# Tokenizer and attention share their two blocks, their set-up stands in the first one, and the experts add into the output with a bounded scatter

### Which function is being tuned?

```python
# x (16, 4000) -> 16 sequences of 250 tokens of width 256
h = tok(x)      # patches of 16: silu([patch, 1s] @ W_h.T + b_h) @ W_o.T + b_o + [patch, 1s] @ W_r.T + b_r
h = h + attn(layernorm(h))    # low-rank q and kv (64), 16 heads of 16, causal softmax, @ W_o
h = h + ffn(layernorm(h))     # router picks 2 of 8 experts for every token
def ffn(x):
    out = 0
    for e in range(8):        # w1: 256 x 1024, w2: 1024 x 256
        y = gelu(x @ w1[e] + b1[e]) @ w2[e] + b2[e]
        out = out + gates[..., e:e + 1] * y      # the gate is 0 for experts that were not picked
    return out
```

### Which lines change?

The tokenizer's set-up and attention's set-up run in one block, one after the other on each engine. Its 16 sequences run at the head of attention's main block, and the first steps of attention (layer norms, transposes and the low-rank projection of sequences 0 and 1) stand between the last pairs. The tokenizer's tiles lie in a part of `ws` that the experts' weights fill later. `b1` is loaded as rows and transposed on PE, where eight transfers of single elements brought it before. Attention's residual sum is stored to `out` and the experts add into `out`; rows behind the 4,000 tokens are left out by a bound, and the copy at the end is gone.

```diff
-        tokenizer(env, ctx)
+        env["tok"] = tokenizer(env)
 # tokenizer: tiles in a part of ws; bodies become functions
+    room = ws[:, :, :, :, :, :, :].rearrange("p e c w d s n -> p (e c w d s n)")
+    at = [10 * 8 * 512]
-                    for e in range(E):
-                        act.dma_start(b1s[:, e, :], b1[e, :].rearrange("(c p) -> p c", p=128)).then_inc(b1_in, 16)
+        sp.dma_start(b1_rows[:, :], b1.rearrange("e (c p) -> (e c) p", p=128)).then_inc(b1_in, 16)
+        pe.wait_ge(b1_in, 16)
+        pe.transpose(ps[:, 7, 0:E * FC], b1_rows[:, :], ident[0:E * FC, 0:E * FC]).then_inc(b1_ps, 1)
+        act.wait_ge(b1_ps, 1)
+        act.copy(b1s[:, :, :].rearrange("p e c -> p (e c)"), ps[:, 7, 0:E * FC])
 # attention, first block
         with nc.Block() as block:
             @block.sync
             def _(sp):
+                tok["prepare_sync"](sp)
                 for k, w in enumerate((W_uq, W_uk, W_uv)):
...
-                load_ln(sp, 0)
...
-                load_res(sp, 0)
                 sp.wait_ge(masks_made, 1)
                 for m in (*unit.values(), *mask["q"], *mask["k"]):
                     sp.dma_start(m[LOW:128, :, :], m[0:LOW, :, :]).then_inc(masks_copied, 16)
+                sp.wait_ge(tok["zero_out"], 16)
                 sp.wait_ge(ccol_in, 64)
                 sp.wait_ge(masks_copied, 16 * 6)
...
+                tok["prepare_scalar"](act)      # ahead of ACT's own set-up
+                tok["prepare_gpsimd"](pool)     # ahead of POOL's own
+                tok["prepare_vector"](dve)      # behind DVE's memsets
+                tok["prepare_tensor"](pe)
 # attention, main block, sync
-                    sp.dma_start(seq_rows(b), h_new[:, :, :]).then_inc(h_kept, 16)
+                    sp.dma_start(out_rows[bass.ds(b * S, S), :].rearrange("(t p) d -> p t d", p=TT), h_new[:, :, :]).then_inc(h_kept, 16)
+                tokens(0)
+                sp.wait_ge(h_stored[0], 16)
+                load_ln(sp, 0)
+                load_res(sp, 0)
+                with sp.Fori(1, 5) as e:
+                    tokens(e)
+                sp.wait_ge(h_stored[1], 16)
                 ahead(-1)
+                for e in range(5, E):
+                    tokens(e)
+                for u in range(2):
+                    sp.wait_ge(h_stored[u], 16 * E)
                 ahead(0)
 # scalar
+                tokens(0, True)
+                with act.Fori(1, 5) as e:
+                    tokens(e)
                 ln1(0)
+                tokens(5)
+                tokens(6, only=(0,))
                 copy_turned(xt_ps, 0, xnt, xn_turned)
+                tokens(6, only=(1,))
                 ln1(1)
+                tokens(7, only=(0,))
                 round_c(0)
+                tokens(7, only=(1,))
                 copy_turned(xt_ps, 1, xnt, xn_turned)
 # vector
+                tokens(0, True)
+                for k in range(2):
+                    for r in COPIES:
+                        dve.tensor_tensor(wul[k][0:LOW, :, :, r, :], ..., ALU.subtract)   # from the first block
+                with dve.Fori(1, 4) as e:
+                    tokens(e)
                 ln1_stats(0)
+                tokens(4)
+                tokens(5)
                 dve.wait_ge(xn_ready, 1)
                 ln1_stats(1)
+                tokens(6)
                 split_c(0)
+                tokens(7)
 # tensor
+                hidden(0, 0)
+                tokens(0, True, False)
+                with pe.Fori(1, 6) as e:
+                    tokens(e, False, False)
                 pe.wait_ge(xn_ready, 1)
                 turn(xn, xt_ps)
+                tokens(6, False, False)
                 pe.wait_ge(xn_turned, 1)
                 pe.wait_ge(proj_in, 16 * 7)
                 compress(0)
+                tokens(7, False, True)
                 pe.wait_ge(xn_ready, 2)
                 pe.wait_ge(c_split, 1)
                 turn(xn, xt_ps)
+                pe.wait_ge(up_low, 1)
                 project(0, 0)
...
+                pe.wait_ge(tok["h_ready"], 2 * E)
                 for b in range(5):
 # experts
-                sp.dma_start(out.rearrange("b s d -> (b s d)").rearrange("(q n) -> q n", q=128),
-                             acc[0:NTOK, :].rearrange("t d -> (t d)").rearrange("(q n) -> q n", q=128)
-                             ).then_inc(out_done, 16)
-                sp.wait_ge(out_done, 16)
...
-                            out=acc[:, :], out_offset=bass.IndirectOffsetOnAxis(ap=target[:, t:t + 1], axis=0),
-                            in_=yt[u][:, t, :], in_offset=None, compute_op=ALU.add).then_inc(y_added, 16)
+                            out=out_rows, out_offset=bass.IndirectOffsetOnAxis(ap=target[:, t:t + 1], axis=0),
+                            in_=yt[u][:, t, :], in_offset=None, compute_op=ALU.add,
+                            bounds_check=NTOK - 1, oob_is_err=False).then_inc(y_added, 16)
```

More of the change, by code:

```diff
@@ L88, in build, with tokenizer @@
         env = dict(locals())
-        tokenizer(env, ctx)
+        env["tok"] = tokenizer(env)
         attention(env)
         experts(env)
-def tokenizer(env, ctx):
+def tokenizer(env):
     nc, ps, ident, identb = env["nc"], env["ps"], env["ident"], env["identb"]
@@ L99, in tokenizer @@
     NJ = IC + DC
[L100 to L163, removed]
-                    for e in range(E):
-                        act.dma_start(b1s[:, e, :], b1[e, :].rearrange("(c p) -> p c", p=128)).then_inc(b1_in, 16)
[L167 to L232, removed]
-                    for u in range(2):
-                        sp.wait_ge(h_ready, 2 * e + u + 1)
-                        sp.dma_start(acc[bass.ds((2 * e + u) * S, S), :].rearrange("(t p) d -> p t d", p=TT),
-                                     hout[u][:, :, :]).then_inc(h_stored[u], 16)
-                with sp.Fori(0, E) as e:
-                    pair(e)
-                for u in range(2):
-                    sp.wait_ge(h_stored[u], 16 * E)
-                sp.wait_ge(b1_in, 16 * E)
-            @block.scalar
-            def _(act):
-                def pair(e, first):
-                    for u in range(2):
-                        act.wait_ge(hid_ps, 2 * e + u + 1)
-                        if not first:
-                            act.wait_ge(h_ps, 2 * e + u - 1)
-                        act.activation(hid[u][:, :, :].rearrange("p (k c) n -> p k (c n)", k=2),
-                                       ps[:, 2 * u:2 * u + 2, 0:2 * S], ACT.Silu).then_inc(hid_ready, 1)
-                pair(0, True)
-                with act.Fori(1, E) as e:
-                    pair(e, False)
-            @block.vector
-            def _(dve):
-                def pair(e, first):
-                    for u in range(2):
-                        dve.wait_ge(h_ps, 2 * e + u + 1)
-                        if not first:
-                            dve.wait_ge(h_stored[u], 16 * e)
-                        dve.tensor_copy(hout[u][:, :, :].rearrange("p t d -> p (t d)"),
-                                        ps[0:TT, 4 + u, :]).then_inc(h_ready, 1)
-                pair(0, True)
-                with dve.Fori(1, E) as e:
-                    pair(e, False)
-            @block.tensor
-            def _(pe):
-                def hidden(s, u):
-                    for c in range(IC):
-                        mm = pe.matmul(ps[:, 2 * u + c // 2, (c % 2) * S:(c % 2 + 1) * S],
-                                       wt[:, c * 128:(c + 1) * 128], xt[:, bass.ds(s * S, S)], start=True, stop=True)
-                    mm.then_inc(hid_ps, 1)
-                def output(s, u, first):
-                    if not first:
-                        pe.wait_ge(h_ready, s - 1)
-                    for t in range(2):
-                        o = ps[0:TT, 4 + u, t * D:(t + 1) * D]
-                        pe.matmul(o, xt[:, bass.ds(s * S + t * TT, TT)], wt[:, IC * 128:NJ * 128],
-                                  start=True, stop=False)
-                        if t == 0:
-                            pe.wait_ge(hid_ready, s + 1)
-                        for c in range(IC):
-                            mm = pe.matmul(o, hid[u][:, c, t * TT:(t + 1) * TT], wot[:, c, :],
-                                           start=False, stop=c == IC - 1)
-                    mm.then_inc(h_ps, 1)
-                def pair(e, first, last):
-                    hidden(2 * e + 1, 1)
-                    output(2 * e, 0, first)
-                    if not last:
-                        hidden(2 * e + 2, 0)
-                    output(2 * e + 1, 1, first)
-                hidden(0, 0)
-                pair(0, True, False)
-                with pe.Fori(1, E - 1) as e:
-                    pair(e, False, False)
-                pair(E - 1, False, True)
@@ new lines, in tokenizer, with sb @@
+    ws = env["ws"]
+    room = ws[:, :, :, :, :, :, :].rearrange("p e c w d s n -> p (e c w d s n)")
+    at = [10 * 8 * 512]
+    def sb(name, shape, dt):
+        size = 2 if dt is F32 else 1
```

(224 more changed lines are left out.)

1 line of the change is left out of this document (added).

### Where does the old version spend its time?

The page is one execution under the profiler, slowest core; times in us unless marked ns, Lnnn a source line. Parts: engine busy times, 40 slices in busy tenths (PEclk is TensorE's granted clock), DMA queues, the critical chain, the costliest instruction groups (busy, mean ns, idle before and its releaser), DMA issues. The chain is left out here.

```text
span 1093.8 us, 28711 instructions
## 1 busy us (share of the span) xinstructions
PE 966.3 (88%) x9286; PEld 810.6 (74%) x9287; DVE 670.7 (61%) x1802; ACT 538.7 (49%) x1057; POOL 256.3 (23%) x299
## 2 busy tenths in 40 slices
PE   3992488999999999999997889999999999999990
PEld 3882366777777777777775678989898989898980
DVE  3112267788888888888885545555555555555550
ACT  2221267888877877878776132323232323232320
POOL 0002000022222122222222502423232323232322
PEclk9997579999999999999998899999999999999995
DMA  3122101222222223322222432323232323232316
GB/s 43 57 64 76 41 20 50 64 85 86 85 77 78 81 77 86 87 85 78 75 86 74 146 114 41 56 43 56 43 57 42 57 42 57 42 58 41 59 22 169
DMA packets 79652, 73.80 MB, mean 67 GB/s; under 512 B 27260, under 2 KB 71094, under 8 KB 79414
## 3 DMA queue, kind: packets, MB, share of 16 engines
q1 hardware_dynamic: 51286, 53.04, 17.5%
q0 software_dynamic: 19424, 19.01, 10.4%
q10 hardware_dynamic: 8896, 1.15, 0.7%
HBM read 43.08 MB, written 33.98 MB: 70 GB/s over the span
## 5 line engine op out<-in xcount | busy, mean ns | idle before, releaser
L1482 ACT ACTIVATE hg<-ps,b1s 128x256 f32<-128x256 f32 x312 | 122.2, 474 | 276.2 <-PE ps L1624 276.2
L1624 PE MATMUL ps<-xs,ws 128*128 128x256 bf16 x1872 | 210.6, 273 | 0.3 <-DVE xs L1513 0.3
L1639 PE MATMUL ps<-ws,hs 128*128 x1872 | 210.6, 273 | 0.0
L1624 PEld LDWEIGHTS ps<-xs,ws 128*128 x1872 | 183.1, 98 | 21.7 <-issue 0.5
L1639 PEld LDWEIGHTS ps<-ws,hs 128*128 128x128 bf16 x1872 | 183.2, 98 | 20.8
L1585 POOL DMA_INDIRECT acc<-yt,target x78 | 127.7, 1638 | 48.6 <-issue 48.6
L802 POOL TENSOR_TENSOR rstd<-var_e,minus_half 125x2 f32<-125x2 f32 x33 | 25.7, 778 | 379.6 <-DVE var_e L912 379.6
L661 ACT ACTIVATE p<-ps 125x752 f32<-125x752 f32 x128 | 102.1, 797 | 18.4 <-PE ps L1160 16.8
L1526 DVE CAST hs<-hg 128x1024 bf16<-128x1024 f32 x78 | 54.2, 695 | 81.3 <-ACT hg L1482 81.3
L1528 DVE TENSOR_TENSOR hs<-hg,hs 128x1024 bf16<-128x1024 f32 x78 | 95.6, 1225 | 2.7
L677 ACT ACTIVATE qs<-ps 2x500 fp32r<-2x500 f32 x128 | 74.1, 579 | 33.2 <-PE ps L1192 31.5
(11 more groups left out here) (215 smaller groups left out, 1594.4 us busy)
## 6 DMA issues: line engine op xcount, KB each, us to landing
wraw<-in_L_ffn_w SPq DMA_DIRECT2D x128, 128.0 KB
tile_in<-rows SPq DMA_DIRECT2D x39, 272.0 KB, 3.0
h_ln<-acc SPq DMA_DIRECT2D x17, 250.0 KB
acc<-hout SPq DMA_DIRECT2D x16, 250.0 KB
h_new<-acc SPq DMA_DIRECT2D x16, 250.0 KB
acc<-h_new SPq DMA_DIRECT2D x16, 250.0 KB
out<-acc SPq DMA_DIRECT2D x1, 4000.0 KB, 14.8
rows<-p SPq DMA_DIRECT2D x5, 272.0 KB
```

Of the source, the lines that this page charges most:

```text
L1482: ins = act.activation(hg[u][:, j, :], hidden(j), ACT.Gelu, bias=b1s[:, bass.ds(e, 1), j])
L1624: mm = pe.matmul(hidden(j), w, xs[u][:, c, xp, :], start=n == 0, stop=n == 3 * DC - 1)
L1639: mm = pe.matmul(ps[:, BY + u, t * D:(t + 1) * D], hs[u][:, j, hp, t * 128:(t + 1) * 128], w, start=j == 0 and hp == 0 and wp == 0, stop=j ...
```

### How long did it take before?

| what | value |
|---|---|
| median of 3 runs (lowest to highest) | 1096.87 us (1096.43 to 1097.65) |
| the profiled execution: time, span | 1095.72 us, 1093.8 us |
| PE busy | 966.3 us (88%) |
| DVE busy | 670.7 us (61%) |
| ACT busy | 538.7 us (49%) |
| POOL busy | 256.3 us (23%) |
| granted TensorE clock, mean of the span | 0.951 |

### Faster or slower?

The kernel now needs 4.6% less time.

| | before | changed |
|---|---|---|
| median of 4 runs (lowest to highest) | 1097.26 us (1096.43 to 1098.26) | 1046.34 us (1044.99 to 1047.64) |
| ratio, 95% interval | | 0.9535 [0.9519, 0.9552] |
| the profiled execution: time, span | 1095.72, 1093.8 us | 1047.64, 1045.9 us |
| first token matmul | 20.8 us | 26.3 us |
| last token matmul ends | 89.8 us | 98.2 us |

The kernel is 50.9 us faster. The two profiled spans differ by 47.9 us, and the lower rows show where: 29.3 us are won by the first projection, 1.9 more by the first matmul of the experts, nothing in the experts' stage (31.2 us ahead at its start, 31.1 at its last matmul), and 16.8 us behind it.

The account below looks back on a forecast made before the run. The prediction took PE to bound the kernel nearly everywhere, standing still at two places. Its terms, 27 + 5 + 16 = 48 us, gave 1049 us; it predicted 1050 us, range 1041 to 1060.

Parts of the forecast that it names:

- The way into attention: From the tokenizer's last matmuls to attention's first projection, 38 us without PE work: projection near 101 us, 27 us less.
- The clock: At attention's start, half clock until 149 us before: full clock with no idle stretch ahead, 5 us gained.
- The end: Behind the last add: the copy from acc to the output goes, 15 us; skipped spare rows may save 1 us.
- The experts' stage: Over the experts' matmuls PE is the bound, so the bound check changes nothing.
- the rival: Experts' adds: bounded scatter dearer on POOL, 12.4 us a tile against PE's 11; 53 us lost, 1102 us; slower 0.02.

### Why was the prediction right, and which step of it failed?

**The main cause, shown.** The change takes away two stretches in which PE, the engine that bounds the kernel, stood still: 29.3 us on the way from the tokenizer into attention, and 16.8 us behind the last matmul. PE's busy time hardly moved (966.3 to 963.1 us). The median fell by 50.9 us to 1046.34; the forecast was 1050. By the two profiled spans the gain is 47.9 us, the 48 us that were forecast, but this agreement is partly luck: the terms were 27, 5 and 16 us, the rows show 29.3, 1.9 and 16.8, and the errors offset each other. The other 3 us of the medians no row shows.

**The way into attention: 27 us forecast, 29.3 measured.** The forecast paid 7 us for a longer first block and took back the 38 us between the last token matmul and the first projection, less some 4 us. The first block became 5.5 us longer (first token matmul at 26.3 us, 20.8 before), because the main block started 1.7 us behind the last mask copy's issue, where 3.5 us had been taken from the old seam; the last mask copies landed 1.8 us behind their issue, 3.6 before. The token pairs began at half clock behind PE's 7.9 us of standing still, and what they had done in their first 7.6 us before took 8.5, which the forecast hadn't counted; 1 us allowed for small waits among the pairs wasn't needed. Two experiments split the gain. With attention's first steps (layer norm, transpose, compress) behind the token pairs the first projection came 11.6 us later and the kernel took 1060.1 us: these steps are a chain over DVE, POOL, ACT and PE with a 250 KB load in it, and among the pairs they cost PE only the 2.5 us of their matmuls. With attention's set-up in a block of its own the main block started 8.7 us later and the kernel took 1058.1 us. The rest, 9.0 us, is arithmetic on the traces and wasn't tested by itself: 5.4 us in which the old set-up waited for the tokenizer's last stores and the barrier (89.8 to 95.2 us), some 3 us by which the old set-up was longer (18.4 against 15.4 us; it also loaded the first sequence), and 1.3 us by which the old first block was longer (20.8 against 19.5 us; its last work was the element-wise load of b1, issued by ACT until 20.35 us); these add up to 9.8 us, within 1 us of it. That the parts add up at all is assumed.

**The clock: 5 us forecast, 2 measured.** This is the step that failed. It read "With no idle stretch ahead it should run at full clock". TensorE entered attention at full clock, after 70 us of dense work, and was back at half clock at 102 us, 3.6 us behind the first projection, until about 119. It had been busy for 2.21 of the 4 us before; its longest wait there was 1.8 us. With 120 dummy matmuls in the gaps the clock stayed full up to 125 us. So attention's own thin start takes the clock away, whatever stands ahead of it. From the first projection to the first matmul of the experts the changed kernel took 514.0 us, and 513.6 in a second trace, where the old one took 515.9: 2 us. Even these 2 us aren't shown to come from the clock: with attention's first steps behind the pairs this stretch began at half clock and took 513.9 us. The price itself was near. From the first projection to attention's sixteenth exponential the old kernel took 72.1 us, the changed one 71.0 and 69.9, and the one with filled gaps 65.9: by these traces a clock that stays full is worth about 6 us against the old kernel, of which the change got 1 to 2. How much of the other 4 to 5 us reaches the end stays open, as the filled kernel's median was lower by only 1.7 us, within the intervals. The Trainium skill ("TensorE: Matmul & The Clock Gate", under "What's actually happening") says that "the default state is throttled, and activity releases the throttle", and its section "HAM oscillation — how this bites in real kernels" has a kernel that falls back to half clock at every wait for data. The trace agrees in kind, with shorter waits: that kernel's are waits for DMA of some 3 to 5 us, while here half clock came behind short bursts with no wait over 1.8 us, and stayed away when the gaps were filled.

**The end: 15 + 1 us forecast, 16.8 measured.** With the copy, the accumulate into acc and its unbounded adds put back, the stretch from the last matmul to the end was 25.1 us again, and the kernel took 1064.3 us. With unbounded adds into acc and no copy, which leaves the experts' part out of the output, it was 10.4 us against 8.4: 2.0 us of the 16.8 are the spare rows of the last tiles, the rest is the copy of 4 MB. The last landing didn't vanish, although all rows of the last two tiles are spare and 0 GB/s moved there (41 without the bound): the span ended 3.15 us after the last add began to be issued. The Trainium skill ("DMA: Bandwidth & Descriptors", "Anatomy of one DMA — SWDGE (gpsimd) path") has a fixed cost per transfer that is "dominated by completion latency, not setup latency". The trace agrees that a cost stays without the bytes: with no row left to add, POOL still waited 1.22 us for the landing, 2.35 with all rows. No run here splits that time into set-up and completion.

**The experts' stage: no effect forecast, none found.** The first matmul of this stage was 31.2 us ahead, the last one 31.1. An add took POOL 1.62 us on the mean with the bound and 1.64 without, so the rival, in which a dearer bounded scatter takes 12.4 us a tile and passes PE's 11, didn't come up. (Its loss was given as 53 us; 39 tiles at 1.4 us are 54.6, and nothing hangs on it.)

**What scatter hides.** From the last projection to the experts' first matmul the same code took 67.6 to 70.2 us in seven traces, and the old kernel 68.3. The changed kernel's first trace had 70.0 there, with the clock at 0.74 between 540 and 580 us (0.87 in its second one). So 1.7 us won earlier were given back in that trace, and single spans are no guide to differences under 3 us. That holds for the clock's 2 us too.

### What carries over to other kernels?

Where the bounding engine stands still at a stage's seam, look at what the seam is made of: a block barrier, a list of transfer issues on one queue, and a dependent chain of the next stage; set-up goes ahead, the chain goes between the last units of the old stage, and each can be priced by its rows beforehand. Moving work into a gap doesn't win the clock as well, unless the next stage itself keeps TensorE dense: here it fell 3.6 us into it. A result that is accumulated in a scratch buffer and copied at the end costs that copy in full where the copy has to wait for the last add, as here (14.7 us); adding to the output, with a bound for the spare rows, takes it away.

### What did the runs show of the hardware that was not expected?

- TensorE fell from full to half clock at 102 us although it had waited no longer than 1.8 us at a time since the token pairs. The moment varied: in two other traces with the same code up to there, one of the kernel with the copy put back and one of the changed kernel itself, the clock was 0.84 over 102 to 110 us where it was 0.50 here.
- Rows that the bound leaves out still count as packets. The software queue shows 19,424 packets with the bound and without, and 16.99 MB against 19.01: 2.02 MB less, which is the 1,984 spare rows of 1 KB (39 tiles of 256 rows, of which 8,000 are real).
- An add whose rows are all left out isn't free: it took POOL the same time to issue, and POOL then waited 1.22 us for its landing while 0 GB/s moved.
- Entering attention at full clock won nothing that these traces show. From the first projection to the experts' first matmul it took 514.0 us with the full clock kept for 3.6 us, 513.6 with it kept for some 10 us, and 513.9 when the stretch began at half clock.
